# A per-step flip in the diffusion of a deformable-convolution block, and five pixel buffers

**Trace summary.** One profiled execution on the slowest core, in us unless ns is written; L12 is line 12 of the kernel. 1 busy time (PEld: TensorE's weight loads), 2 busy tenths in 40 slices (PEclk: granted clock), 3 DMA queues, 4 the chain that ended last, 5 costly groups with the idle time before them and its releaser, 6 DMA issues.

```text
span 826.2 us, 11337 instructions
## 1 busy us (share of the span) xinstructions
PE 746.8 (90%) x4376; PEld 580.7 (70%) x4376; DVE 528.7 (64%) x791; ACT 197.1 (24%) x388; POOL 550.9 (67%) x589
## 2 busy tenths in 40 slices
PE   9989898999999999999999999999999998655556
PEld 7746746887688766886778767876688667644445
DVE  5765678567875877667865777587866785422212
ACT  3302501351025201441035101530144102100000
POOL 2000377777777777777777777777777777777773
PEclk9999999999999999999999999999999999855565
DMA  6200333443335333533345333533353334533332
GB/s 182 71 17 1 94 106 106 132 136 107 111 107 163 107 111 107 164 106 105 112 124 146 107 111 108 163 105 112 107 164 102 108 110 117 153 114 103 109 109 62
DMA packets 53597, 92.54 MB, mean 112 GB/s; under 512 B 12504, under 2 KB 33832, under 8 KB 53544
## 3 DMA queue, kind: packets, MB, share of 16 engines
q0 software_dynamic: 27648, 75.53, 31.4%
q1 hardware_dynamic: 25704, 16.14, 7.0%
q10 hardware_dynamic: 192, 0.15, 0.1%
HBM read 79.37 MB, written 12.40 MB: 111 GB/s over the span
## 4 chain that ended last, share of the span: by engine, by line
PE 60%; POOL 16%; issue 6%; DVE 3%; ACT 2%; DMA 1%; POOLq 0%; DVEq 0%; ACTq 0%
PE banks L946 47%; POOL pixels L480 16%; PE banks L949 13%; DMA pixels<-table,index 1%; ACT gates L861 1%; DVE prod L657 1%; DVE prod L665 1%; ACT sampled_T L868 1%; DVE weighted L745 1%; DVE banks L669 0%; ACT banks L917 0%; DVE x L726 0%; POOLq L192 0%; DVE p_arr L506 0%; ACT r_arr L843 0%
## 5 line engine op out<-in xcount | busy, mean ns | idle before, releaser
L480 POOL DMA_INDIRECT pixels<-table,index x576 | 545.8, 948 | 263.3 <-issue 174.5
L949 PE MATMUL banks<-const,weighted 128*128 128x128 f32 x1280 | 182.4, 295 | 51.7 <-DVE weighted L745 38.0
L946 PE MATMUL banks<-prod,const 128*128 128x448 f32 (+4 forms) x720 | 210.6, 438 | 9.6 <-DVE prod L665 7.8
L949 PEld LDWEIGHTS banks<-const,weighted 128*128 128x128 f32 x1280 | 160.5, 156 | 75.6 <-DVE weighted L745 39.8
L745 DVE TENSOR_TENSOR weighted<-pixels,banks 128x2304 f32<-128x2304 f32 (+1 forms) x66 | 163.4, 2477 | 64.5 <-DMA pixels<-table,index 63.7
L946 PEld LDWEIGHTS banks<-prod,const 128*128 128x128 f32 x720 | 111.5, 191 | 94.3 <-issue 77.8
L868 ACT ACTIVATE sampled_T<-banks 128x512 f32<-128x512 f32 (+1 forms) x128 | 55.9, 437 | 429.4 <-PE banks L949 429.2
L946 PEld LDWEIGHTS banks<-conv_w,xT 128*128 128x128 f32 x576 | 93.2, 191 | 12.6 <-issue 7.7
L946 PE MATMUL banks<-conv_w,xT 128*128 128x64 f32 (+2 forms) x576 | 99.2, 325 | 0.0
L657 DVE TENSOR_TENSOR prod<-coef,banks 128x1024 f32<-128x1024 f32 x80 | 94.7, 1216 | 6.0 <-ACT coef L921 5.1
L946 PE MATMUL banks<-filt,sampled_T 128*128 128x64 f32 x640 | 85.0, 283 | 6.2 <-ACT sampled_T L868 6.2
(11 more groups left out here) (115 smaller groups left out, 500.2 us busy)
## 6 DMA issues: line engine op xcount, KB each, us to landing
pixels<-table,index POOLq DMA_INDIRECT x576, 2.7
table<-xn SPq DMA_DIRECT2D x48, 128.0 KB
table<-xn SPq DMA_DIRECT2D x16, 144.0 KB
x<-x_in SPq DMA_DIRECT2D x30, 64.0 KB, 2.1
out_dram<-x SPq DMA_DIRECT2D x60, 32.0 KB
table<-corner_w SPq DMA_DIRECT2D x16, 70.0 KB
const<-const_in SPq DMA_DIRECT2D x2, 384.0 KB, 5.0
table<-corner_w SPq DMA_DIRECT2D x8, 62.0 KB
```

The source lines that it names most:

```text
L480: pool.indirect_dma_start(out=pixels[:, col % NB, k, :], out_offset=None, in_=table[0:(u + 1) * TY * TX, :], in_offset=bass.IndirectOffset ...
L946: return pe.matmul(dst, lhsT, rhs, start=start, stop=stop, skip_group_check=True)
L949: return pe.matmul(dst, data, moved, start=start, stop=stop, is_transpose=True, skip_group_check=True)
```

**Timings so far.**

| | before |
|---|---|
| time of the profiled execution | 828.01 us |
| its span | 826.2 us |
| TensorE busy | 746.8 us (90%) |
| TensorE's weight loads | 580.7 us (70%) |
| VectorE busy | 528.7 us (64%) |
| GpSimd busy | 550.9 us (67%) |
| ScalarE busy | 197.1 us (24%) |
| mean granted clock of TensorE | 0.939 |

**Task.**

```python
# layer 0: n = groupnorm(x); g, g1 = relu(bn(depthwise3x3(n))); gy, gx = sobel(n)
# Dx = 1/(gy*gy/4 + 1); Dy = 1/(gx*gx/4 + 1); D = 1/(1 + 2*Bx + 2*By)
for _ in range(5):
    prev = h
    h = D * (c0 * h0 - 2.0 * E * h + cm_x * roll(h, 1, axis=2) + cp_x * roll(h, -1, axis=2)
             + cm_y * roll(h, 1, axis=3) + cp_y * roll(h, -1, axis=3))
    h = h + D * (2.0 * DT) * fsrc
    h0 = prev
x = x + relu(bn(h))
# layer 1, on groupnorm(x): a 3x3 convolution gives offsets and a mask for 9 taps; each tap is
# sampled bilinearly from 4 corners; the 9 x 64 sampled values are multiplied by a filter
x = x + out
```

**Modification.** The state changes layout at every step. In steps 0, 2 and 4 the products lie with the pixels in the partitions and come out with the channels in the partitions (two columns of 64 channels in each block of 128); in steps 1 and 3 it goes back. Each move is a flip (a transpose by TensorE) added in PSUM, with the identity or a shifted identity as the moved matrix, and neighbours are taken by where a block starts or by that matrix. For the steps of the other layout all five coefficients, c0 and the force are flipped as well, and ScalarE copies them out. Step 0 has no seed; its own coefficient takes c0 in. VectorE adds the force from the copy that fits the step's layout. The five products are five instructions with a few small ones for the rims, and TensorE waits for each by itself. The output's batch norm and relu are one instruction of ScalarE, followed by four flips back. The presets of the gates' banks go from TensorE to ScalarE, image 0's gradients take sums and differences made on VectorE, the input tiles are a ring of four, and the pixel buffers are five and not six. The three lists are new: image 0's offsets (`off+0`) stand ahead of image 1's gradients (`gy+1`, `gx+1`), which stood ahead of them.

```diff
-NB = 6
+NB = 5
+RING = 4
...
+OWN, TO_RIGHT, TO_BELOW, TO_LEFT, TO_ABOVE = range(NDIR)
+TURNED_COEF = {"O": OWN, "R": TO_LEFT, "U": TO_BELOW, "L": TO_RIGHT, "B": TO_ABOVE, "C": NDIR, "F": NDIR + 1}
+
+
+
+AT_Y = 3 * C + 2 * WC + H
+AT_RIGHT, AT_BELOW = (C, AT_Y), (AT_Y, C)
+AT_LEFT, AT_ABOVE = (2 * C + WC, AT_Y + WC), (AT_Y + WC, 2 * C + WC)
+AT_OWN = AT_Y + 2 * WC + H
+PROD_ALL = AT_OWN + WC
...
+         "fR": [("tR", 5, "act", "tR")],
+         "fL": [("tL", 5, "act", "tL")],
+         "fF": [("tF", 5, "act", "tF")],
+         "fC": [("tC", 5, "act", "tC")],
+         "fU": [("tU", 0, "act", "tU")],
+         "fB": [("tB", 0, "act", "tB")],
+         "fO": [("tO", 1, "act", "tO")],
...
+        x_ring = [sb(f"x1_{i}", [P, WC]) for i in range(RING)]
+        x1 = [x_ring[u % RING] for u in range(UNITS)]
...
+        y_T = squares2[:, :]
...
-        prod = sb("prod", [P, NDIR, WC])
+
+        coef_T = sb("coef_T", [P, NDIR + 2, WC])
+        c0_T, force_T = coef_T[:, NDIR, :], coef_T[:, NDIR + 1, :]
+        prod = sb("prod", [P, PROD_ALL])
...
+                    if g == 0 and RING <= u + RING - 1 < UNITS:
+
+                        sp.wait_ge(s_store, 16 * SIDES * (u * GROUPS_U + 1))
+                        for i in range(SIDES):
+                            load_side(sp, u + RING - 1, i)
...
+            def differences():
+
+                dve.wait_ge(s_xn, 1)
+                dve.tensor_tensor(sum_x, xn[:, 2 * C:], xn[:, 0:WC - 2 * C], ALU.add).then_inc(s_dif, 1)
+                dve.tensor_tensor(dif_x, xn[:, 2 * C:], xn[:, 0:WC - 2 * C], ALU.subtract).then_inc(s_dif, 1)
...
+            def first_own_factor(u):
+
+                dve.wait_ge(s_full, full(u, "own"))
+                dve.wait_ge(s_d, u + 1)
+                if u:
+                    dve.wait_ge(s_h, STEPS * u)
+                dve.scalar_tensor_tensor(own_prod, bank(u, "own"), 6.0, d_arr[:, :], ALU.add, ALU.mult).then_inc(s_first, 1)
...
             def seed(u, m):
                 n = u * STEPS + m
-                if m == 0:
-                    dve.wait_ge(s_init, u + 1)
-                    dve.wait_ge(s_force, u + 1)
-                    dve.wait_ge(s_c0, u + 1)
-                    if u:
-                        dve.wait_ge(*emptied(u - 1, "main2"))
-                else:
-                    dve.wait_ge(s_prod, 3 * n)
-                seq(dve.tensor_tensor(target(m), c0[:, :], source(m) if m == 0 else target(m), ALU.mult))
-                dve.tensor_tensor(target(m), target(m), force[:, :], ALU.add).then_inc(s_seeded, 1)
-
-            def pair_product(u, m, i):
-                n = u * STEPS + m
+                dve.wait_ge(s_c0, u + 1)
+                if m % 2 == 0:
+                    dve.wait_ge(*emptied(u, "tC"))
+                dve.wait_ge(s_prod, 5 * n)
+                if m % 2 == 0:
+                    dve.wait_ge(*emptied(u, "tF"))
+                seq(dve.tensor_tensor(target(m), (c0[:, :], c0_T)[1 - m % 2], target(m), ALU.mult))
+                dve.tensor_tensor(target(m), (force[:, :], force_T)[1 - m % 2], target(m), ALU.add).then_inc(s_seeded, 1)
+
+            def products_x(u, m):
+
+                n, h, k = u * STEPS + m, source(m), coefficients(m)
                 if m:
                     dve.wait_ge(s_h, n)
-                elif i == 0:
+                else:
                     dve.wait_ge(s_init, u + 1)
                     dve.wait_ge(s_edge, u + 1)
                     dve.wait_ge(*emptied(u, "edge"))
-                else:
+                    if u == 0:
+                        dve.wait_ge(s_setup, 1)
+                if m % 2:
+                    for what in "RL":
+                        dve.wait_ge(*emptied(u, "t" + what))
+                odd, gap = m % 2, 2 * WC
+                left, right = AT_LEFT[odd], AT_RIGHT[odd]
+                dve.tensor_tensor(prod[:, left:left + WC], k[:, TO_LEFT * WC:(TO_LEFT + 1) * WC], h, ALU.mult).then_inc(s_prod, 1)
+                ins = dve.tensor_tensor(prod[:, right:right + WC], k[:, TO_RIGHT * WC:(TO_RIGHT + 1) * WC], h, ALU.mult)
+                if odd:
+
+                    first, far = P - H, WC - 2 * P + H
+                    ins = dve.tensor_tensor(both(right - H, left + WC - right + H, [1, H]),
+                                            two_of(k, TO_RIGHT * WC + first, gap + far, [1, H]), two_of(h, first, far, [1, H]),
+                                            ALU.mult)
+                ins.then_inc(s_prod, 1)
+
+            def products_y(u, m):
+
+                h, k, odd = source(m), coefficients(m), m % 2
+                below, above = AT_BELOW[odd], AT_ABOVE[odd]
+                if m == 0:
+                    dve.wait_ge(s_coef, u + 1)
+                if odd:
+                    for what in "UB":
+                        dve.wait_ge(*emptied(u, "t" + what))
+                    for i, at in ((TO_BELOW, below), (TO_ABOVE, above)):
+                        dve.tensor_tensor(prod[:, at:at + WC], k[:, i * WC:(i + 1) * WC], h, ALU.mult).then_inc(s_prod, 1)
+                    return
+                dve.tensor_tensor(both(below + C - 1, above - below - C + 1, [C, WS]),
+                                  two_of(k, TO_BELOW * WC, 2 * WC + C - 1, [C, WS]), two_of(h, 0, C - 1, [C, WS]), ALU.mult)
+                for i, at, a in ((TO_BELOW, below, 1), (TO_ABOVE, above, 0)):
+                    dst = wc(prod[:, at:at + WC])[:, :, 1 - a:C - a]
+                    dve.tensor_tensor(dst, wc(k[:, i * WC:(i + 1) * WC])[:, :, a:C - 1 + a], wc(h)[:, :, a:C - 1 + a],
+                                      ALU.mult).then_inc(s_prod, 1)
+
+            def own_product(u, m):
+                h = source(m)
+                if m == 0:
                     dve.wait_ge(s_init, u + 1)
-                    dve.wait_ge(s_coef, u + 1)
-                dirs = slice(1 + i, 5, 2)
-                dve.tensor_tensor(prod[:, dirs, :], coef[:, dirs, :],
-                                  source(m).unsqueeze(1).to_broadcast([P, 2, WC]), ALU.mult).then_inc(s_prod, 1)
-
-            def own_product(u, m):
-                if m:
-                    dve.wait_ge(s_h, u * STEPS + m)
-                else:
-                    dve.wait_ge(*emptied(u, "own"))
-                dve.tensor_tensor(prod[:, 0, :], coef[:, 0, :], source(m), ALU.mult).then_inc(s_prod, 1)
-
-            def final_scale(u):
-                dve.wait_ge(s_h, (u + 1) * STEPS)
-                dve.tensor_tensor(wc(target(0)), wc(target(0)), every_col(bn_scale[:, :], WS), ALU.mult)\
-                   .then_inc(s_y, 1)
+                    dve.wait_ge(s_first, u + 1)
+                    dve.scalar_tensor_tensor(own_prod, own_prod, 1.0, h, ALU.subtract, ALU.mult).then_inc(s_prod, 1)
+                    return
+                if m % 2:
+                    dve.wait_ge(*emptied(u, "tO"))
+                dve.tensor_tensor(own_prod, coefficients(m)[:, 0:WC], h, ALU.mult).then_inc(s_prod, 1)
 
             def final_add(u):
-                dve.wait_ge(s_shifted, u + 1)
-                dve.scalar_tensor_tensor(x1[u][:, :], target(0), 0.0, x1[u][:, :], ALU.max, ALU.add)\
-                   .then_inc(s_layer, 1)
+                dve.wait_ge(s_back, u + 1)
+                dve.tensor_tensor(x1[u][:, :], banks[:, 3, :], x1[u][:, :], ALU.add).then_inc(s_layer, 1)
...
+            def preset_gate(u, g):
+
+                act.wait_ge(s_bias, 1)
+                if u == 0 and g == 1:
+                    act.wait_ge(s_preset_bank, 1)
+                else:
+                    act.wait_ge(*emptied(u, ("main1", "conv0")[g]))
+                act.activation(wc(bank(u, f"conv{g}")), every_col(bias[:, g, :], WS), ACT.Copy).then_inc(s_preset[g], 1)
+
+            def turned_coefficient(u, what):
+                act.wait_ge(s_full, full(u, "t" + what))
+                if u:
+
+                    act.wait_ge(s_prod, 5 * (STEPS * u - 1))
+                    if what == "C":
+                        act.wait_ge(s_seeded, (STEPS - 1) * u)
+                    if what == "F":
+                        act.wait_ge(s_h, STEPS * u - 1)
+                act.activation(coef_T[:, TURNED_COEF[what], :], bank(u, "t" + what), ACT.Copy).then_inc(s_act, 1)
+
+            def normed_output(u):
+                act.wait_ge(s_h, (u + 1) * STEPS)
+                act.wait_ge(s_bn_out, 1)
+                act.activation(y_T, target(0), ACT.Relu, bias=bn_shift[:, 2:3], scale=bn_scale[:, 2:3]).then_inc(s_y, 1)
...
+            def first_gradient_x(u):
+                wait_bank_empty(u, "gx")
+                pe.wait_ge(s_dif, 2)
+                dst = bank(u, "gx")
+                mm(dst[:, inner], M["smooth"], dif_x, True)
+                mm(dst[:, 0:C], M["smooth"], x[:, C:2 * C])
...
-                    mm(wc(dst), ones[:, :], every_col(shift_w[:, g, :], WS), True)
+                    pe.wait_ge(s_preset[g], u + 1)
...
+            def turn_coefficient(u, what):
+                if what in "RL":
```

(181 more changed lines are left out.)

302 lines of the change are left out of this document (150 added, 152 removed).

**Forecast.** GpSimd's 576 gathers bound the kernel (94 us front, 720 gathers, about 12 tail); steps 4 to 5, path to step 1 about 3 and order 5 make 13 us, less 2 for the clock: 816 us, range 809 to 825.

**After the run.** Faster: a run takes 1.6% less time than it did.

| | before | after |
|---|---|---|
| time, median of 10 runs each | 827.79 us (825.59 to 829.23) | 815.99 us (810.51 to 817.3) |
| span of the profiled execution | 826.2 us | 812.3 us |
| TensorE busy | 746.8 us | 685.4 us |
| ScalarE busy | 197.1 us | 243.5 us |
| VectorE busy | 528.7 us | 526.9 us |

The ratio of after to before is 0.9842, with a 95% interval of 0.9816 to 0.9868: 1.6% or 13 us faster by the ratio, 11.8 us by the two medians. TensorE lost 61 us of busy time, nearly five times that.

A forecast was written before the change was run, and what follows sets the result against it.

The forecast's parts named there:

- That GpSimd bounds the kernel and TensorE does not: Whole kernel: GpSimd's 576 gathers, one every 1.252 us, set the time, about 720 us, though TensorE is busier.
- That work taken from TensorE in the loop brings only slack: Loop of images: work TensorE loses there gains no time; only the front before the first gather counts.
- The way to slower that the prediction thought strongest: Seven changes of image: five buffers and VectorE's fixed order make GpSimd wait about 3 us each; about 835 us; slower overall 0.07.
- The steps: Image 0's diffusion: a step falls from about 6.1 to 5.1 us, set by VectorE; 4 to 5 us over four.
- What leaves the path to step 1: Front before step 1: gate presets, two gradient matmuls and the first seed leave the path; about 3 us gained.
- The order in front of the offsets: Between image 0's second norm and offsets: the next image's 5.76 us of gradients move behind the offsets; 5 us gained.
- The clock: Front's new steps: TensorE idle about half of each, so its granted clock drops towards 0.60; 2 us taken back.

The follow-up runs named there:

- image 0 thinned: Kernel before, with the matmuls of the moves along both axes left out of image 0's five diffusion steps alone; 825.75 us, ratio 0.9952.

**Why the prediction was right, and where its steps were off.**

The prediction was 816 us, in a range of 809 to 825. Measured were 815.99 us. The main cause is the one it named: GpSimd's string of 576 gathers takes 720 to 721 us in either kernel, and the change lets it start at 79.3 us and not at 93.8. How these 14.5 us are made up came out otherwise than forecast.

**That GpSimd bounds the kernel and TensorE does not** held. With the moves of images 1 to 7 (the matmuls that shift the products to their neighbours) taken out of the kernel before, the string ran from 94.3 to 813.9 us, as it does with them (93.8 to 813.7), and the time fell by 3 us only; in the trace that gain lies behind the last gather.

**That work taken from TensorE in the loop brings only slack** was true, and it left out that the kernel needs some. Before, image 1's indices came 5.3 us before the gather that needed them. When the offsets of image 0 were put ahead of image 1's gradients in the kernel before, image 1 came too late, GpSimd stood still for 6.8 us, and the kernel took 835.54 us, 6.4 us more than the kernel before. The way to slower that the prediction thought strongest, waits at the changes of image, is thus real, but it hangs on TensorE's order and clock and not on the buffers: five buffers alone took 828.91 us against 829.16. In the changed kernel image 1 has 15.5 us in hand, and GpSimd waits 0.6 us for a buffer in the whole string.

**The steps** were taken for 4 to 5 us and gave 7.25 (from 25.3 us for steps 1 to 4 down to 18.1). This is the term that was mis-sized, on both sides. Before, the four steps lasted 6.2, 6.2, 6.8 and 6.2 us and not 6.1; image 1's first sums stood in the third. After, they last 4.9, 4.6, 4.7 and 3.9 us and not 5.1: products that don't wait for each other start every 0.60 us though each is shown as 0.68 long, and the last step needs no seed (the two sums that set the next bank) behind it. That a step is now VectorE's held: in step 2 it starts one instruction after the other without a wait. With three steps padded by unused matmuls, so that image 0's sum with its input came 6.1 us later, the kernel took 819.08 us; by the ratios to the kernel before that is 3.3 us more than the changed kernel (not clear of the noise) and 5.9 more than the same kernel with the clock held by unused matmuls (812.05 us).

**What leaves the path to step 1** was taken for 3 us and gave 2.75, which is in part luck. 1.6 us were gained by the first norm already, by fewer unused matmuls at the start (8, 10 and 9 before, 6, 4 and 6 after), a term that the prediction leaves out. By the first product of step 0 the gain was 4.4 us, and it fell back to 2.75 by the first product of step 1, because step 0 itself took 9.45 us and not 7.82. In the trace its stretch now holds flips of the coefficients and ScalarE's copies of them, for which the prediction puts nothing down. No run takes these parts one by one.

**The order in front of the offsets** was taken for 5 us with the clock kept. From the end of the steps to the first gather 4.5 us were gained in the trace, a halved clock included: 1.1 up to the second norm's scale and 3.4 from there to the indices. With the gradients put back ahead of the offsets the changed kernel took 819.62 us, 5.1 us more by the ratios.

**The clock** was taken for 2 us. With unused matmuls in TensorE's idle time the clock stayed up, the first gather came at 77.6 us, 1.7 us earlier, and the kernel took 812.05 us (0.9811 of the time before, against 0.9842, a difference of 2.6 us; the intervals overlap). So the size fits, within a noise as large as itself. That the clock would fall was right, its place was not. The steps, with TensorE about two thirds busy, kept the full clock in the profiled execution; it fell behind them, at 66 us, when the norm of image 0 left TensorE idle for 2.7 us after other gaps, and the low clock lasted into the offsets, which took 4.94 us and not 4.10.

In that execution the clock was 1.00 from 45 to 60 us, where TensorE did mostly flips with a few matmuls among them; in another, with the same steps, it fell at 52 us. The Trainium skill (TensorE: Matmul & The Clock Gate, Part 4: PE-mode transpose) says that the full clock does not engage for transposes. The first execution speaks against it, the second could be read for it, and the matmuls among the flips keep the traces from settling it.

So the forecast of the front was 11 us (13 less 2 for the clock), and the profiled execution gained 14.5, which is 3.5 more: 2.25 in the steps, 0.25 less up to step 1, and 1.5 more behind the steps, where 5 less 2 were forecast and 4.5 came. Of these 14.5 the string of gathers, 1.5 us longer, took some back, and the end gave 0.9. That execution took 814.13 us against 828.01; the median of ten gained 11.8 us. The median thus lies on the forecast in part by luck: the steps were priced too low, and most of the changed kernel's other executions are slower than the one in the trace.

What stays open: what the changed kernel's runs differ by. The ten fall into two groups, four from 810.5 to 811.7 us and six from 815.5 to 817.3, and the median of 815.99 is at the lower edge of the second. The four runs with the clock held lay between 810.9 and 813.1 us, near the faster group, and the offsets take 4.10, 4.94 or 7.7 us, by where the clock comes back; so the clock is a likely cause. It is not shown: two further executions, the profiled one among them, took 813.9 and 814.1 us, between the groups, and the start of an execution varies too (in one trace of the kernel before with image 0 thinned, the first norm came 1.2 us late with nothing changed ahead of it).

**What to carry to other kernels.**

Ask first which engine issues at an even pace and never waits; here one row with 0.6 us of waiting in 720 us outweighed a chain of waits that gave TensorE 60%. Where such a string bounds the kernel, price only what stands before its first and behind its last instruction, and then look how many microseconds in hand every later delivery has, since that reserve says how much of a shorter front can be kept. Compare the marks of two traces from the very start: here 1.6 us were gained before the part that the change was about. And when work is taken from TensorE or moved away from a gap, look at the granted clock behind it: of two changes that shortened the front on paper by 5 to 9 us, one (the moves left out in image 0) kept 4 us and the other (the offsets put ahead of the gradients in the kernel before) made it slower, and in both traces the halved clock took its share.

**What the runs showed that was not expected.**

- The halved clock acts like a new wait. Putting 5.76 us of gradients behind the offsets made these 3.6 us longer (7.71 against 4.10 us), because the gradients had been what kept TensorE busy.
- Unused matmuls cut both ways. At the start of the kernel before, the first norm's second sum stood ready for 1.2 us behind them. In the idle time of the changed kernel's front they kept the clock up and brought the first gather 1.7 us forward; whether the time fell (0.9811 of the time before with them, 0.9842 without) is not clear of the noise.
- With identical instructions ahead of it, the clock fell at 66 us in one execution and at 52 us in another, so one trace of a front with gaps is not enough.
- Flips of 128 x 128 in a row take 0.12 us each where the granted clock was 1.00 (16 in 1.94 us), and 0.23 us where it was 0.50 (16 in 3.68 us in the last columns). Twenty-two flips after products on VectorE took 3.03 us, paced by the products.
